# Output projection: transposes of the first block ahead of the last average

### What does this kernel compute?

```python
for e in range(E):                       # E = 3, HD = 256
    ...
    att = jnp.einsum('btd,bsd->bts', qe, ke) * scale
    att = _masked_softmax(att, mask[None])          # causal
    ys.append(jnp.einsum('bts,bsd->btd', att, ve))
ys = jnp.stack(ys, axis=2)
combined = (ys * w_e[..., None]).reshape(Bx, Tx, Cx)
return combined @ Wp + bp                # added to x by the caller
```

### What was edited?

For the last expert the six transposes of block 0, and ScalarE's and VectorE's reading of them, move from behind the last average to ahead of it: on TensorE between `turn(2, 9)` and `average(2, 9)`, on ScalarE between the high part of the last row's probabilities and the store of row 8, on VectorE between their low part and `take(9)`. The definitions of the buffers and semaphores move up with them. No instruction is added or left out.

```diff
+    def out_transposes(pe, b):
+        pe.wait_ge(yt_in[b % 2], 16 * (b // 2 + 1))
+        if b:
+            pe.wait_ge(moved, b)
+        for k in range(KT):
+            last = pe.transpose(ps_t[:, k * P:(k + 1) * P], yt[b % 2][:, k * P:(k + 1) * P], ident[:, :])
+        last.then_inc(out_turned, 1)
+
+    def out_high(act, b):
+        act.wait_ge(out_turned, b + 1)
+        if b >= 2:
+            act.wait_ge(product, b - 1)
+        act.activation(yT[b % 2][0][:, :, :], ps_t[:, 0:C_IN].rearrange("p (k c) -> p k c", k=KT), ACT.Copy
+                       ).then_inc(high_moved, 1)
+
+    def out_low(dve, b):
+        dve.wait_ge(high_moved, b + 1)
+        dve.tensor_tensor(yT[b % 2][1][:, :, :], ps_t[:, 0:C_IN].rearrange("p (k c) -> p k c", k=KT),
+                          yT[b % 2][0][:, :, :], ALU.subtract).then_inc(moved, 1)
...
             if e + 1 < EXPERTS:
                 project(e + 1, 0)
+            else:
+
+                pe.wait_ge(a_free, EXPERTS * (NB + CT) + 1)
+                out_transposes(pe, 0)
             average(e, NB - 1)
...
             high_prob(NB - 1)
+            if e == EXPERTS - 1:
+                out_high(act, 0)
             store(e, NB - 2)
...
             if e + 1 < EXPERTS:
                 set_edges(e + 1)
+            else:
+                out_low(dve, 0)
             take(NB - 1)
...
-        pe.wait_ge(a_free, EXPERTS * (NB + CT) + 1)
-        transposes(0)
         thirds.wait(pe, EXPERTS - 1)
         for b in range(NB):
             if b + 1 < NB:
-                transposes(b + 1)
+                out_transposes(pe, b + 1)
             products(b)
...
-        for b in range(NB):
...
+        for b in range(1, NB):
+            out_high(act, b)
...
         dve.wait_ge(bias_in, 16)
-        low_part(0)
         for b in range(NB):
             if b + 1 < NB:
-                low_part(b + 1)
+                out_low(dve, b + 1)
             close(b)
```

More of the change, by code:

```diff
@@ L1937, in run_experts @@
     y_out = [sem(f"y_out_x{u}") for u in (0, 1)]
+    bias_row, yt, yT, xt, out_t = (places[n] for n in ("bias_row", "yt", "yT", "xt", "out_t"))
+    ps_t, ps_o = banks[:, 0:2 * BANK], [banks[:, i * BANK:(i + 2) * BANK] for i in (4, 6)]
+    (bias_in, out_turned, high_moved, moved, product, out_taken, out_ready) = (
+        sem(n + "_o") for n in ("bias_in", "out_turned", "high_moved", "moved", "product", "out_taken", "out_ready"))
+    yt_in, xt_in, out_left = ([sem(f"{n}_o{u}") for u in (0, 1)] for n in ("yt_in", "xt_in", "out_left"))
+    def out_transposes(pe, b):
[15 more added lines that the diff above has]
+                          yT[b % 2][0][:, :, :], ALU.subtract).then_inc(moved, 1)
     @block.sync
@@ L2337, in _ @@
     def _(pe):
[L2338 to L2344, removed]
         def products(b):
```

### What does the profiler show before the change?

The page is one execution under the profiler, slowest core; times in us unless marked ns, Lnnn a source line. Parts: engine busy times, 40 slices in busy tenths (PEclk is TensorE's granted clock), DMA queues, the critical chain, the costliest instruction groups (busy, mean ns, idle before and its releaser), DMA issues. The chain is left out here.

```text
span 1242.8 us, 17596 instructions
## 1 busy us (share of the span) xinstructions
PE 1155.6 (93%) x6542; PEld 981.0 (79%) x6542; DVE 859.6 (69%) x1801; ACT 499.5 (40%) x914; POOL 185.0 (15%) x257
## 2 busy tenths in 40 slices
PE   2799999996999999999997999699999999999897
PEld 1466666775888888888886888589888988898897
DVE  7988887988899988676667799645543553365243
ACT  4778885323464464011143454432332242224110
POOL 4644442200000000000001142220120030003000
PEclk9999999997999999999998999899999999999899
DMA  7111121141642114212245112310020012003143
GB/s 248 44 56 56 48 77 38 74 174 60 231 135 69 51 44 135 85 66 80 82 133 205 49 63 77 109 57 1 22 94 6 5 48 68 1 14 107 64 160 120
DMA packets 51922, 101.06 MB, mean 81 GB/s; under 512 B 6440, under 2 KB 27020, under 8 KB 51838
## 3 DMA queue, kind: packets, MB, share of 16 engines
q1 hardware_dynamic: 46990, 94.84, 22.6%
q10 hardware_dynamic: 4608, 4.98, 1.2%
q0 software_dynamic: 240, 0.12, 0.1%
HBM read 70.36 MB, written 29.57 MB: 80 GB/s over the span
## 5 line engine op out<-in xcount | busy, mean ns | idle before, releaser
L1184 PE MATMUL banks<-xl,weight_m 128*128 128x257 f32 x800 | 179.5, 385 | 4.4 <-DVE weight_m L1024 4.3
L1184 PEld LDWEIGHTS banks<-xl,weight_m 128*128 128x128 f32 x800 | 152.7, 192 | 29.8 <-DVE weight_m L1024 7.9
L1783 PE MATMUL banks_x<-xl,part_high 128*128 128x512 f32 (+1 forms) x400 | 102.4, 348 | 7.6 <-DVE part_low L1601 7.6
L1077 ACT ACTIVATE weight_m<-weight_m,src_col 128x512 f32<-128x512 f32 (+1 forms) x120 | 76.5, 649 | 63.3 <-DVE weight_m L1015 63.2
L727 PE MATMUL banks<-skips_high,xT 128*128 128x512 f32 x240 | 88.2, 417 | 0.0
L727 PE MATMUL banks<-weight_high,xT 128*128 128x512 f32 x240 | 87.5, 418 | 0.0
L1364 PE MATMUL banks<-skips_m,xT_m 128*128 128x512 f32 (+1 forms) x480 | 85.1, 336 | 0.0
L1783 PEld LDWEIGHTS banks_x<-xl,part_high 128*128 128x128 f32 x400 | 71.0, 195 | 17.4 <-DVE part_low L1601 8.1
L446 DVE TENSOR_SCALAR key_hot<-key_ids,key 128x360 bf16<-128x360 f16 x316 | 83.3, 326 | 0.3 <-DVE key L532 0.3
L1364 PEld LDWEIGHTS banks<-skips_m,xT_m 128*128 128x128 f32 x480 | 74.4, 190 | 9.4
L1364 PE MATMUL banks<-weight_high,xT_m 128*128 128x512 f32 (+1 forms) x320 | 81.0, 340 | 0.0
(11 more groups left out here) (293 smaller groups left out, 2515.7 us busy)
## 6 DMA issues: line engine op xcount, KB each, us to landing
xl_rows<-xl_t SPq DMA_DIRECT2D x10, 514.0 KB, 3.4
xl<-xl_rows SPq DMA_DIRECT2D x4, 1285.0 KB, 7.2
skip<-out_p SPq DMA_DIRECT2D x10, 512.0 KB, 2.9
skip_t_m<-skip SPq DMA_DIRECT2D x10, 512.0 KB, 3.3
w_raw<-in_L_ffn_Wqk SPq DMA_DIRECT2D x6, 768.0 KB, 5.7
xt<-in_x SPq DMA_DIRECT2D x10, 384.0 KB, 3.8
out_m<-in_x SPq DMA_DIRECT2D x10, 384.0 KB, 3.0
skip<-out_m SPq DMA_DIRECT2D x10, 384.0 KB, 2.3
```

Of the source, the lines that this page charges most:

```text
L1077: act.activation(weight[n % WEIGHTS][:, 0:wide], weight[n % WEIGHTS][:, 0:wide], ACT.Exp, bias=src_col[:, s, head, 1:2]).then_inc(exp_read ...
L1184: last = pe.matmul(sums[r % 2][:, k, 0:HID + 1], weight[n % WEIGHTS][:, k * P:(k + 1) * P], xl[:, head, s, :] if r else xl_0[:, s, :], sta ...
L1783: last = pe.matmul(sums[r % 2][:, k, bank, 0:columns], of[:, k * P:(k + 1) * P], to[:, s, at:at + columns], start=(s == 0 and i == 0), sto ...
```

### How fast was the old version?

| what | value |
|---|---|
| time, median of 3 | 1244.21 us (1243.3 to 1244.82) |
| profiled execution: its time, its span | 1244.6 us, 1242.8 us |
| TensorE busy | 1155.6 us, 93% of the span |
| VectorE, ScalarE busy | 859.6 us, 499.5 us |
| last row's transposes (L2033, 10) | 1149.55 to 1150.86 us |
| high part of the last row's probabilities (L2161) | from 1150.89, 1.24 us |
| low part of it (L2252) | from 1152.16, 1.49 us |
| block 0's high part (L2375) | from 1161.59, 0.81 us |
| block 0's low part (L2382) | from 1162.51, 0.96 us |
| first load of `yt` issued (L2313) | 1126.9 us |
| end of the last product of the projection | 1236.34 us |

### What happened to the run time?

Run time went down by 0.56%.

The changed kernel took 1237.49 us (median of 6 runs, 1235.63 to 1238.26), the kernel before 1243.32 us (1241.7 to 1244.82). The ratio is 0.9944, 95% interval 0.9934 to 0.9954: faster by 0.46 to 0.66%, or 5.7 to 8.2 us (the interval's ends times 1243.32). The profiled execution took 1237.65 us, its span is 1235.9 us.

What follows compares the result with a forecast made beforehand. TensorE sets the end: the last average, then ten blocks of products. Saving 3.50 us of waiting, plus 0.85 and 0.75 us from full clock, gives 5.1 in all: 1239.1 us, range 1235.6 to 1240.6.

Steps and rivals of the forecast that it cites:

- The waiting for block 0's copy and subtraction is gone: Behind the last average on TensorE: block 1's transposes follow at once, from 1160.11 instead of 1163.61, saving 3.50 us.
- The average stays at half clock: Last average, behind its own idle stretch: about 2 us of idle stay, so clock 0.50 and 6.56 us stay.
- the other case: Moved transposes keep the clock up: last average's 30 matmuls about 3.6 us instead of 6.56, time 1236.1 us; 3 in 10.
- Block 1's transposes and block 0's products get the full clock: Without the idle stretch behind the average: transposes 0.66 instead of 1.51 us, first 54 products 6.47 instead of 7.22.
- likeliest case: Wait behind the average gone, full clock behind it, average still at half clock: 5.1 us saved, 1239.1 us.
- Slower, because the clock stays low through block 0's products: Clock at half through block 1's transposes and all block 0's products: adds 7.1 us, 1246.2 in all; unlikely, slower 0.01.

### Why was the prediction right on the direction and the range, and missed the clock?

The changed kernel is faster for two reasons. TensorE no longer waits 3.33 us, between the last average and block 1's transposes, for ScalarE and VectorE to read block 0's transposes. And its clock stays at full speed (granted clock 1.00) where it ran at half before, which takes 4.3 us from the last average, block 1's transposes and block 0's products. The prediction had the first part, and of the second 1.6 us; the largest piece, the average at full clock, it left to a case with 3 chances in 10.

**The waiting for block 0's copy and subtraction is gone: right.** The prediction said that block 1's transposes would follow the average at once, which saves the time in which TensorE waited for ScalarE and VectorE to empty the PSUM banks. Before, 3.33 us lay between the end of the average and these transposes; after, none. The copy (0.81 us) and the subtraction (0.95 us) run from 1152.88 to 1155.38 us, while the average ends at 1158.43. The prediction had 3.50 us for this, as it took the start of block 0's transposes (1160.11) for the place where block 1's would begin; the average ended at 1160.28.

**The average stays at half clock: wrong, and the main miss.** The prediction reasoned that about 2 us of idle time stay ahead of the average, so that it stays at half clock as before, and gave the other case 3 in 10. The average took 3.86 us instead of 6.58, 2.72 less, at a granted clock of 1.00. Adding six unused transposes to the kernel before, in this gap, was enough for that: the average took 3.86 us, and the kernel 1239.78 us against 1243.99 (ratio 0.9971, 0.9961 to 0.9982). With the changed kernel's transposes behind the gap instead of in it, the average was back at 5.98 us and the kernel took 1240.45 us against 1243.99, where the changed kernel took 1237.15. So it was the transposes inside the gap that kept the clock, and not chance: three profiles of kernels that keep the changed order in the gap (the changed kernel twice, and once with twelve transposes more) all have 3.85 or 3.86 us. They also cut the idle time from 2.85 to 2.20 us, and no run tells whether the clock answered to the work or to the shorter idle time.

**Block 1's transposes and block 0's products get the full clock: right in size (0.85 and 0.74 us), with a reason that is enough but not needed.** The prediction put this down to the idle 2.69 us behind the average being gone. The kernel with the transposes behind the gap bears that out: the clock fell for its average, and yet with no idle time behind it block 1's transposes took 0.65 us and block 0's products 6.47. But with the six unused transposes in the gap the idle 2.69 us were all there, and the transposes behind them took 0.85 us and the products 6.49: the full clock again, save a little. So either half of the change gives this piece. In the one execution with 48 unused transposes in the gap, the clock did fall behind an idle stretch of the same length (1.35 and 7.52 us). What decides whether these 2.7 us cost anything stays open.

**The sum.** 3.33 + 0.85 + 0.74 is 4.9 us, against a forecast of 5.1; with the 2.72 of the average and 0.13 of the other blocks it is the 7.77 us of the profiled stretch. The measured ratio of 0.9944 (0.9934 to 0.9954) is 5.7 to 8.2 us; the prediction's likeliest case of 5.1 us lies outside of that, its other case of 8.1 just inside. So the measured time came into its range of 1235.6 to 1240.6 us because that range reached over the other case as well. The changed kernel's median of 1237.49 lies between the forecasts of 1239.1 and 1236.1, which were counted from 1244.21 for the kernel before, where the six runs have 1243.32.

**Slower, because the clock stays low through block 0's products: did not come.** They took 6.48 us, and the granted clock was 1.00.

**The split.** The clock alone (six unused transposes in the gap) took 3.7 us off the stretch from the last row's transposes to the last product. The earlier copy and subtraction without the kept clock of the average (transposes behind the gap) took 3.7 too; that has the clock of block 1's transposes and block 0's products in it, and pays 1.51 us for block 0's transposes. Both together took 7.77 us in one profile of the changed kernel and 7.2 in another. Later waits take a part of the gain. In the kernel before and in the first profile of the changed kernel TensorE never waited for a load of `y_rows` in this stage. In the second profile, and in those of the other kernels with transposes in or behind the gap, it waited 0.2 or 0.3 us, with 48 unused transposes 0.6, and with 16 of them ahead of the last row's scores 1.0.

A rule in the Trainium skill would have spoken for the forecast that missed. "TensorE: Matmul & The Clock Gate", section "Part 4: PE-mode transpose", says that transposes do not count as activity for the clock gate as matmuls do, and do not raise it to full speed. This case's runs, whose transposes are matmuls of 128x128 fp32 with the identity, do not agree, as far as keeping the clock goes: six transposes alone made the difference between 6.58 and 3.86 us for the average, and in the run with 48 of them the granted clock was 1.00 in a window that held only transposes (21 in 2.00 us).

### What carries over to other kernels?

Work that depends on nothing late can pay twice in a gap of the engine that sets the end: here the move saved the 3.3 us of its own wait, and kept the clock up behind the gap, where 30 matmuls took 3.86 us instead of 6.58. So price such a move twice, once by the waits and once by the granted clock of what follows; where the rows on both sides of a gap show the clock falling, take the kept clock as a full rival, even if the gap is only partly filled. And before a gain is put down to an idle stretch that vanished, run a kernel that keeps this stretch and has the rest of the change: here the work behind it was at full clock all the same.

### What did the runs show of the hardware?

- A small amount of work kept the clock: with 2.85 us idle between matmuls the clock fell to 0.50 (1.2 GHz) in the kernel before, and with 2.90 us with the transposes behind the gap; with six transposes (0.82 us as the timeline has them) and then 2.20 us idle it stayed at 1.00 (2.4 GHz), in three profiles of three.
- Idle stretches of one length do not always cost the same: 2.69 us behind the average brought the clock down in the kernel before and in the run with 48 transposes. They did not with 16 transposes ahead of the last row's scores, nor where only the first gap was partly filled. Each is one trace; where the stretch falls in the program may be the reason, which is not shown.
- The Trainium skill, "TensorE: Matmul & The Clock Gate", section "What's actually happening", says that the gate's watch runs free of the program, so that what is lost varies with its phase. The trace with 16 extra transposes is in keeping with that, with 5.35 against 6.56 us for the same 30 matmuls behind the same 2.85 us. How much of this comes from run to run and how much from the program can't be told, as the kernel before has one trace. The changed kernel's average took 3.86 us in both of its profiles.
